# Gram matrices ahead of the query products, and four first products cut into slices inside an elimination recursion, in an eight-core audio block

**Profiler page.** One profiled execution on the slowest core, in us unless ns is written; L12 is line 12 of the kernel. 1 busy time (PEld: TensorE's weight loads), 2 busy tenths in 40 slices (PEclk: granted clock), 3 DMA queues, 4 the chain that ended last, 5 costly groups with the idle time before them and its releaser, 6 DMA issues.

```text
span 291.9 us, 6920 instructions; the slowest of 8 cores (290.4 to 291.9 us)
## 1 busy us (share of the span) xinstructions
PE 284.9 (98%) x2573; PEld 258.0 (88%) x2573; DVE 244.5 (84%) x566; ACT 221.8 (76%) x453; POOL 204.0 (70%) x247
## 2 busy tenths in 40 slices
PE   7999799999999999999999999999999999999995
PEld 2688668889989998998999999899899999889995
DVE  3566897999999997999999799999979935757894
ACT  2556759988879896887899688779687988947751
POOL 7483007899878998679997666788747770268884
PEclk9999669999999999999999999999999999999999
DMA  7933000000000000000000000000000000000002
GB/s 153 290 73 74 1 0 2 3 0 2 0 2 0 2 2 2 0 2 0 2 2 1 3 1 2 0 2 0 3 2 0 3 0 2 0 2 0 3 17 52
DMA packets 6517, 5.19 MB, mean 18 GB/s; under 512 B 4589, under 2 KB 5973, under 8 KB 6485
## 3 DMA queue, kind: packets, MB, share of 16 engines
q1 hardware_dynamic: 5753, 4.19, 5.8%
q10 hardware_dynamic: 732, 0.58, 0.8%
HBM read 3.24 MB, written 0.51 MB: 13 GB/s over the span
## 4 chain that ended last, share of the span: by engine, by line
PE 90%; ACT 6%; DVE 2%; issue 1%; DVEq 0%
PE ps L1161 42%; PE ps L1177 9%; PE ps L1064 7%; PE ps L1190 5%; PE ps L267 3%; PE ps L1245 2%; PE ps L1095 2%; PE ps L1104 2%; PE ps L1096 2%; PE ps L1126 1%; ACT Fh L1551 1%; PE ps L1057 1%; PE ps L1353 1%; ACT ps L1402 1%; PE ps L1134 1%
## 5 line engine op out<-in xcount | busy, mean ns | idle before, releaser
L1709 POOL TENSOR_TENSOR Fl<-fx,Fh 128x496 fp32r<-128x496 f32 x94 | 116.9, 1255 | 35.3 <-DVE Fh L1918 33.8
L1161 PE MATMUL ps<-fkh,Fh 128*124 128x248 f32 x384 | 71.2, 293 | 0.0
L1929 DVE SCALAR_TENSOR_TENSOR fx<-fg,mix,ps 128x496 f32<-128x496 f32 x94 | 67.8, 722 | 0.2
L1402 ACT ACTIVATE ps<-fq,mix 128x496 f32<-128x496 f32 x96 | 65.4, 684 | 0.7 <-DVE fx L1929 0.4
L1161 PE MATMUL ps<-fkh,Fl 128*124 128x248 f32 x384 | 65.2, 278 | 0.0
L1161 PE MATMUL ps<-fkl,Fh 128*124 128x248 f32 x384 | 64.7, 277 | 0.0
L1918 DVE TENSOR_REDUCE Fh<-fx 128x496 fp32r<-128x496 f32 x89 | 58.9, 662 | 0.0
L1481 ACT COPY probT<-ps 124x496 f32<-124x496 f32 x64 | 36.7, 574 | 27.1 <-PE ps L1177 26.8
L1161 PEld LDWEIGHTS ps<-fkh,Fh 128*124 128x124 f32 x384 | 54.0, 186 | 2.0 <-ACT Fh L1551 0.3
L1472 ACT ACTIVATE prob<-ps,nmax 124x248 f32<-124x248 f32 x128 | 52.5, 465 | 2.4 <-DVE nmax L2015 2.1
L2015 DVE TENSOR_REDUCE nmax<-ps 124x2 f32<-124x496 f32 x64 | 42.7, 667 | 13.3 <-PE ps L1161 13.1
(11 more groups left out here) (273 smaller groups left out, 493.6 us busy)
## 6 DMA issues: line engine op xcount, KB each, us to landing
xt<-in_x SPq DMA_DIRECT2D x3, 224.0 KB, 6.1
late<-in_late SPq DMA_DIRECT2D x1, 644.0 KB, 10.3
oT<-in_wall SPq DMA_DIRECT2D x1, 520.0 KB, 11.1
zs<-zh SPq DMA_DIRECT2D x8, 62.0 KB, 2.1
zs<-zl SPq DMA_DIRECT2D x8, 62.0 KB, 2.1
out_dram<-h_all SPq DMA_DIRECT2D x4, 112.0 KB
wf<-in_wf SPq DMA_DIRECT2D x1, 416.0 KB, 8.6
weights<-in_weights SPq DMA_DIRECT2D x1, 256.0 KB, 6.9
```

The costliest lines, as they stand in the source:

```text
L1161: mm = pe.matmul(dst, F_[:, u % 2, o, ft, b * N + t * NT:b * N + (t + 1) * NT], k_[:, par, ft, b * N:(b + 1) * N], start=n == 0, stop=n == ...
L1402: nc.scalar.activation(part(n), fq[:, (par + shift) % 2, ft, :], ACT.Copy, scale=mix[:, 0, ft, head:head + 1]).then_inc(part_ready, 1)
L1709: gp.tensor_tensor(Fl[:, u % 2, o, ft, :], fx[:, k % 4], Fh[:, u % 2, o, ft, :].bitcast(F32), ALU.subtract).then_inc(lo_ready, 1)
L1929: nv.scalar_tensor_tensor(out=mixed_tile(n), in0=fg[:, (par + shift) % 2, ft, :], scalar=mix[:, 1, ft, head:head + 1], in1=part(n), op0=AL ...
```

**Timings so far.**

| what | value |
|---|---|
| time, median of 3 runs | 316.92 us (295.3 to 325.21) |
| the profiled execution's own time | 293.67 us |
| its span, slowest core | 291.9 us (cores 290.4 to 291.9) |
| mean granted TensorE clock of the cores | 0.979 to 0.988 |
| PE busy | 284.9 us (98%) |
| VectorE, ScalarE, GpSimd busy | 244.5 (84%), 221.8 (76%), 204.0 us (70%) |
| HBM read, written | 3.24 MB, 0.51 MB |

**Computes.**

```python
xq, kq = ste_sign(x), ste_sign(kernel)                 # x: (64, 250, 128), kernel: (3, 128, 64)
y = conv_general_dilated(xq, kq, (1,), 'VALID') + bias  # (64, 248, 64)
h = (y - moving_mean) * rsqrt(moving_var + BN_EPS) + beta

z = layernorm(h)
q, k, v = split_heads(z @ w_qkv.T + b_qkv)             # 8 heads of 8 channels
qgr, _ = jnp.linalg.qr(q)
kgr, _ = jnp.linalg.qr(k)
attn_grass = einsum('bhnd,bhmd->bhnm', qgr, kgr) ** 2 * grassman_scale
dots = einsum('bhnd,bhmd->bhnm', q, k)
a = concatenate([dots * scale, dots ** 2 * riem_scale, attn_grass], axis=1)
a = softmax(mix_of_24_maps(batchnorm(a)))              # conv_w (8 x 24), conv_b
h = h + (a @ v).reshape(b, n, c) @ w_proj.T + b_proj

f = layernorm(h)
H = gelu(f @ W1 + b1)
h = h + chosen_expert(softmax(H @ Wg + bg), H @ Wd[e] + bd[e])
```

**Modification.**

- The first products T_Q2 to T_K3 are taken out of the front on TensorE; the front now has all four pairs' `turn_z` and `project` together, then the Grams, then T_Q1 and the gather. T_Q2, T_Q3, T_K1, T_K2, T_K3 come after the gather, and T_V after the tops.
- VectorE made four of them straight from PSUM with one instruction each ahead of the recursion. Now ScalarE evicts each with its bias (`keep_linear`), and VectorE multiplies in 6 slices each, 24 in all, of which 23 stand between dependent instructions of the recursion and one behind them.
- The low halves of the first expert weights and biases were two `rest` stages of TensorE with four evictions by ScalarE. GpSimd now copies the high parts after the front and subtracts in slot 3 of the last pair (`low_experts`).
- x of the third pair is loaded by SyncE's queue, ahead of the weights, where it was the last load of ScalarE's queue.
- `turn_x(1)` stands ahead of `conv(0)` and `turn_x(2)` ahead of `conv(1)`; the idle matmuls behind the first 16 of the front go from 21 to 12; those beside `m_products` from 7 to 9, five of them ahead of the wait for the last `rest`.
- The bias of the projection comes last in its sum; its low part, and the order of several small steps, move between engines.

```diff
                 load_x(sp, 1)
+                load_x(sp, 2)
                 load(sp, "weights")
...
+                def fill_front(n):
+
+                    for _ in range(n):
+                        pe.matmul(ps[:, X_BANK + 3, :], busy[:, 0:128], busy[:, 128:], start=True, stop=True)
...
-                        pe.wait_ge(qkb_low, 1)
                     pe.wait_ge(zl_ready, p + 1)
                     for b in range(2):
                         dst = ps[0:NT, Y_BANK + p, b * 4 * C:(b + 1) * 4 * C]
                         at = slice(b * NT, (b + 1) * NT)
-                        pe.matmul(dst, ones2[:], qkb[:], start=True, stop=False)
-                        pe.matmul(dst, zl[:, p, at], wqkh[:], start=False, stop=False)
+                        pe.matmul(dst, zl[:, p, at], wqkh[:], start=True, stop=False)
                         pe.matmul(dst, zh[:, p, at], wqkl[:], start=False, stop=False)
-                        mm = pe.matmul(dst, zh[:, p, at], wqkh[:], start=False, stop=True)
+                        pe.matmul(dst, zh[:, p, at], wqkh[:], start=False, stop=False)
+                        if p == b == 0:
+                            pe.wait_ge(pool_filled, 6)
+                            pe.wait_ge(qkb_low, 1)
+                        mm = pe.matmul(dst, ones2[:], qkb[:], start=False, stop=True)
...
                 turn_x(0)
-                keep_busy(8, 3)
+                keep_busy(3, 3)
+                turn_x(1)
+                keep_busy(1, 3)
                 conv(0)
-                turn_x(1)
-                keep_busy(3, 3)
                 turn_x(2)
                 conv(1)
+                keep_busy(1, 3)
                 turn_x(3)
                 conv(2)
-                keep_busy(3, 3)
+                keep_busy(2, 3)
+                conv(3)
+                fill_front(2)
                 turn_z(0)
-                conv(3)
-                keep_busy(2, 0)
+                fill_front(3)
                 turn_z(1)
                 project(0)
+                turn_z(2)
                 project(1)
+                turn_z(3)
                 grams(0)
-                for _ in range(5):
-                    pe.matmul(ps[:, X_BANK + 1, :], busy[:, 0:128], busy[:, 128:], start=True, stop=True)
-                project_q(0, T_Q1)
-                turn_z(2)
+                project(2)
+                project(3)
                 grams(1)
-                project_q(1, T_Q2)
-                turn_z(3)
-                project(2)
-                project_q(0, T_Q3)
-                project(3)
                 grams(2)
-                project_q(2, T_K1)
                 grams(3)
-                project_q(0, T_K2)
-                project_q(0, T_K3)
+                project_q(T_Q1)
                 gather()
 
-            def front_scalar(act, keep_q1, keep_k1):
+            def front_scalar(act, keep_q1):
...
                 channel_std()
                 keep_x(0)
                 keep_x(1)
+                keep_x(2)
                 high_wqk()
-                keep_x(2)
+                keep_x(3)
+                high_bias()
                 deviation(0)
-                high_bias()
-                keep_x(3)
                 deviation(1)
                 split_z(0)
+                deviation(2)
                 high_weights(Q_COLS)
                 split_z(1)
-                high_weights(KV_COLS)
-                deviation(2)
+                deviation(3)
+                split_z(2)
                 keep_qk(0)
+                split_z(3)
                 keep_qk(1)
                 mixing_roots()
-                deviation(3)
-                split_z(2)
-                split_z(3)
-                keep_q1()
+                high_weights(KV_COLS)
                 keep_qk(2)
                 keep_qk(3)
-                keep_k1()
+                keep_q1()
...
                 norm(1)
-                low_weights(slice(0, C), Q_COLS, HI_Q, POOL_Q_DONE)
+                low_bias()
                 center(2)
-                low_weights(slice(0, C), KV_COLS, HI_KV, POOL_KV_DONE)
                 norm(2)
                 center(3)
                 norm(3)
                 scale_factors()
                 twin_factor()
+                low_weights(slice(0, C), Q_COLS, HI_Q, POOL_Q_DONE)
                 mixing_products()
-
-            def front_vector(dve, product):
+                low_weights(slice(0, C), KV_COLS, HI_KV, POOL_KV_DONE)
...
                 signs(1)
+                signs(2)
                 features(0)
-                signs(2)
+                signs(3)
                 moment_sums(0)
-                signs(3)
                 mean_variance(0)
                 features(1)
                 inverse(0)
...
                 mean_variance(1)
                 features(2)
                 inverse(1)
-                low_bias()
-                split_z(0)
                 moment_sums(2)
                 mean_variance(2)
-                split_z(1)
+                split_z(0)
+                inverse(2)
                 features(3)
                 moment_sums(3)
-                inverse(2)
                 mean_variance(3)
+                split_z(1)
+                inverse(3)
+                split_z(2)
+                split_z(3)
                 own_blocks(0)
-                inverse(3)
                 inverses()
-                split_z(2)
                 own_blocks(1)
-                split_z(3)
-                product(T_Q2)
-                product(T_Q3)
                 own_blocks(2)
+                own_blocks(3)
                 shift()
-                own_blocks(3)
-                product(T_K2)
-                product(T_K3)
...
                         front_tensor(pe, product, gather)
+                        for k in (T_Q2, T_Q3, T_K1, T_K2, T_K3):
+                            product(k)
                         gather_tops()
+                        product(T_V)
                         pe.wait_ge(minus_ready, 1)
                         pe.wait_ge(qs_high, 1)
                         pe.wait_ge(side_free, PROLOGUE.index(T_K3) + 1)
                         rest(R_QS, ((128, 0, qa[:], qs[:]),))
-                        product(T_V)
-                        pe.wait_ge(expert_hi, 3)
+                        pe.wait_ge(expert_hi, 1)
                         pe.wait_ge(b_step, 1)
                         for n, (lo, hi) in enumerate(WALL_THIRDS):
                             rest(R_WALL + n, ((128, 0, packed["wall"][:, lo:hi], wlh_all[:, lo:hi]),))
-                        y_bias = cst["y_bias"][0:Y_LOW + 1]
-                        rest(R_Y, ((128, 0, cst["w1"], w1h[:]), (Y_LOW + 1, HID, y_bias[:, 0:Y_FIRST], y_parts[:, 0:Y_FIRST])))
-                        rest(R_Y + 1, ((Y_LOW + 1, 0, y_bias[:, Y_FIRST:], y_parts[:, Y_FIRST:]),))
+                        keep_busy(5, FILL_BANK)
                         pe.wait_ge(rest_free, RESTS_TAKEN[R_WALL + 2])
+                        m_products(M_BANK, 2 * H, ident[0:BH, 0:2 * H], wide_ready)
                         keep_busy(4, FILL_BANK)
-                        m_products(M_BANK, 2 * H, ident[0:BH, 0:2 * H], wide_ready)
-                        keep_busy(3, FILL_BANK)
                         product(T_G1)
                         keep_busy(1, FILL_BANK)
                         product(T_G2)
                         keep_busy(1, FILL_BANK + 1)
                         product(T_G3)
-                        pe.wait_ge(rest_free, RESTS_TAKEN[-1])
                         m_products(COMPACT_BANK, B, bmask[0:BH, 0:B], m_ready)
...
+                        def keep_linear(k):
+
+                            at, bias = LINEAR[k]
+                            keep_raw(k, fx[:, at, :], bias)
...
-                        y_row = slice(Y_LOW, Y_LOW + 1)
-
-                        front_scalar(act, lambda: keep_raw(T_Q1, qa[:], 0), lambda: keep_raw(T_K1, ka, FT))
-                        nc.scalar.copy(qs[:], qa[:]).then_inc(qs_high, 1)
+
+                        front_scalar(act, lambda: keep_raw(T_Q1, qa[:], 0))
+                        keep_linear(T_Q2)
+                        keep_linear(T_Q3)
+                        keep_raw(T_K1, ka, FT)
+                        keep_linear(T_K2)
+                        keep_linear(T_K3)
                         nc.scalar.activation(minus[:], ident, ACT.Copy, scale=-1.0).then_inc(minus_ready, 1)
-                        tile2(T_K1, kx[:, 0, :], ka)
-                        act.wait_ge(tile2_ready[T_K1], 1)
-                        high_k(0, 2)
-                        act.wait_ge(side_free, PROLOGUE.index(T_K2) + 1)
-                        high_k(1, 0)
-                        act.wait_ge(unit_row, 2)
-                        high_k(2, 1)
-                        nc.scalar.copy(w1h[:], cst["w1"]).then_inc(expert_hi, 1)
-                        nc.scalar.copy(y_parts[:], cst["y_bias"][0:Y_LOW + 1]).then_inc(expert_hi, 1)
-                        keep_rest(R_QS, qs[C:], slice(C, 128), tokens)
-
```

(119 more changed lines are left out.)

**After the run.** Run time stayed within half a per cent, down by 0.46%.

The changed kernel took 294.37 us (median of 7 runs, 294.02 to 294.91), the kernel before 295.37 us in the same comparison (median of 5 runs, 295.22 to 296.19). The ratio is 0.9954, 95% interval 0.9938 to 0.9971 (the quotient of the two medians, 0.9966, lies inside it): faster by 0.5%, a third of what was forecast.

What follows compares the result with a forecast made beforehand. TensorE was taken to bound the loop, with VectorE's recursion the last thing it waits for: 6 - 1.5 - 0.5 = 4 us off 293.67 us, about 290 us (1.4% less), range 286 to 316 us.

Steps and rivals of the forecast that it cites:

- TensorE bound behind the recursion: Loop behind the first 50 us: TensorE stays full, so a microsecond taken from the front comes off the end.
- The recursion would start 6 us earlier: Front: last variance near 16 us, about 7 us behind it, so recursion starts near 23 us instead of 29.04.
- The slices would cost 1.2 to 1.8 us: VectorE's recursion: 23 of 24 slices inside, 0.05 to 0.08 us exposed each; 1.5 us in the sum.
- the forecast's way to slower: Recursion and first slots: TensorE at half clock, late ScalarE evictions holding the slices; 297 us; chance of slower 0.11.
- GpSimd's work in the last pair: Low halves of expert weights cost GpSimd some 2 us there, up to 1 us counted; 0.5 us in the sum.

Runs made afterwards that it cites:

- the second comparison: The changed kernel once more, no edit, against the kernel before on another chip occasion: ratio 0.9942 (0.9879 to 1.0006), executions of 292.41 to 294.61 us.

**Why the prediction was right in direction and wrong in size.**

The forecast was 290 us, 1.4% less, from 6 us won in the front, 1.5 us spent on the slices and half a microsecond on GpSimd. The time fell by 0.5% (ratio 0.9954; the medians are 295.37 and 294.37 us). That it lies in the range of 286 to 316 us says little, as that was taken from the spread of the times before the change. **The main cause of the outcome:** the recursion starts only 2.8 us earlier instead of 6 (3.4 us in a second trace), since a list of TensorE's of 7.74 us follows a tile that GpSimd delivers late; so it ends only 2.1 us earlier (2.7 us in the second trace), and 1.1 us of that is taken back by TensorE's clock, which the change itself lets fall. With seven more idle matmuls to hold TensorE busy the kernel took 290.99 to 291.91 us, where the changed kernel took 292.41 to 294.61 us on that chip.

- **TensorE bound behind the recursion, so that a microsecond won there comes off the end: right as to the loop.** From the first `nmax` (VectorE's maximum of the first score tile) to the last, the lead over the kernel before stayed within 0.04 us in the second trace of the changed kernel (1.57 and 1.54 us). What is won ahead of the loop arrives at the end; what was won ahead of `m_products` does not all reach the loop.

- **The recursion would start 6 us earlier: the step that missed most. It starts 2.8 us earlier** (28.57 to 25.74 us; 3.4 us in a second trace of the changed kernel). The forecast let VectorE's list of variances decide, with the last one near 16 us, and added 7 us behind it. The last one stood at 17.4 us (16.9 us in the second trace), and 8.3 us lie behind it; but it is not the variance of the last pair that they wait for. What stands ahead is the normalised tile of the third pair, which GpSimd delivers at 17.9 us: its own list, with the low half of the bias newly on it for 0.73 us, leaves few gaps. Behind that tile TensorE works 7.74 us up to the recursion's start: a projection still owed to the second pair, both later pairs, the Grams, the first query product and the gather. The change shortened this stretch only from 8.36 to 7.74 us. Of the other 2.2 us, 0.9 us came from the tile, which GpSimd delivers earlier (it stood at 18.8 us), and 1.3 us from its transpose, which no longer waits behind a product and idle matmuls. When ScalarE's and VectorE's waits ahead of the first pair's normalisation were taken off, the recursion started at 25.03 us, no more than 0.15 us sooner than in the changed kernel's own second trace, and the time was no lower than the change itself gives; but GpSimd's first step had become 0.3 us longer there, so what those waits are worth by themselves stays open.

- **The slices would cost 1.2 to 1.8 us: too much. They cost 0.6 to 0.7 us.** The recursion grew from 15.39 to 16.01 us in the median, 0.03 us a slice, half of the least that was estimated. The rest of a slice's 0.24 us does not show in the recursion's length. Had the slices cost the 1.5 us of the sum, little would be left of the gain. Nor did evictions by ScalarE hold the slices up by more than this, as the forecast's way to slower had it.

- **GpSimd's work in the last pair, up to 1 us: wrong, it costs nothing.** The subtractions take 2.8 us on GpSimd, but the difference to the kernel before is the same, within 0.02 us, at the first and the last score tile of that pair.

- **The clock was named, but as the way to slower and not as a term of the sum: this is the omitted term, 1.1 to 1.2 us.** In the changed kernel TensorE's work on the low halves of `wall` and five idle matmuls end 0.7 to 2.4 us ahead of the recursion's first result, and the granted clock falls to half, the lower of its two levels (1.2 GHz), from about 42 us to 46 us. From the cast of the recursion's result to VectorE's T_G2 step (a feature of the third kind of score) it then takes 3.7 us, where it took 2.6 us. In one execution of the changed kernel, two cores kept the clock and took 2.6 us, a third lost it and took 4.1 us for the same instructions. With twelve idle matmuls in place of five, three cores had no gap and all kept the clock, and so did two of the other five; the median was 2.6 us again. Over all traces of both kernels and of the variants that keep the idle matmuls behind `m_products`, none of 17 cores without a gap lost the clock, and 32 of 39 with one did. The Trainium skill, "TensorE: Matmul & The Clock Gate", Part 1, says the same in kind: how busy the array has lately been sets whether its clock is halved; the traces agree. Which of the cores with a gap fall is not shown: some kept the clock behind 1.8 us, others lost it behind 0.8 us. Removing the six idle matmuls behind `m_products` made T_G2 0.7 us sooner but left the clock at half into the first scores, and the loop began 1.8 us later.

- **The metric sharpens this.** The time is that of the slowest of eight cores. In the kernel before, all eight took 2.6 us from the cast to T_G2 in one trace and six of eight in another; in the changed kernel they take 3.4 to 4.1 us, but for two cores of one trace, and the slowest is likely to be one of them. In one execution a core lost its clock at 11 us, in the front, and started the recursion 3.2 us behind the others: 294.61 us instead of 292.4 to 292.8 us. Single cores with such a mean clock (0.97) stand in the runs of the kernel before, too, so this is not shown to come from the fewer idle matmuls of the front.

- **Open:** in its first trace the changed kernel ran at a granted clock of 0.81 from 57.5 us on, for 5 us on cores 0 to 3 and 15 us on cores 4 to 7, and lost 1.2 us in the median. A second trace of the same kernel does not have it, nor does any of four variants of it, nor either of two traces of the kernel before. It hardly was an accident of one execution: in the seven executions of the changed kernel in that comparison, the mean clock of cores 4 to 7 is 0.971 to 0.976, where it is 0.979 to 0.984 in the four of the second comparison. The kernel before was also slower there (295.22 to 296.19 us, against 293.59 to 294.62 us for most runs of the second comparison). That speaks for the chip or the time of that comparison and not for the change, but no trace of the kernel before was taken there.

**What to carry to other kernels.**

Ask of a stage that is pulled forward not only which engine's list ends it, but which engine then has a list of its own behind the last input: here 7.74 us of TensorE's work followed the third of four tiles. Work cut into small slices and laid between dependent steps can be nearly free (0.03 us for a slice of 83 elements a partition). When the matmul work beside a long serial stage gets shorter, look for the gap it leaves at that stage's end: a standstill of 0.7 to 2.4 us cost 1.1 to 1.5 us afterwards, and seven idle matmuls that nothing waits for gave back 1.1 us of the kernel's time, though on three cores they outlasted the stage and held up its result.

**What was not expected of the hardware.**

- Whether a core's clock falls differs from core to core in one execution of one program. Of eight cores, two kept it in the second trace of the changed kernel, five with the longer filling. A look at one core's trace would have given 2.6 or 4.1 us for the same passage by chance.
- A third value of the granted clock, 0.81, stood on all cores of a die at once. The Trainium skill, "TensorE: Matmul & The Clock Gate", Part 1, names a peak-current limit at 13/16 of full clock for a whole die when three or more cores run dense matmuls, which fits the value and the fact that all four cores of a die show it for nearly the same time. It also says that the limit holds while the load lasts. Here it ended after 5 and 15 us with TensorE as busy as before, and seven other traces of these kernels, with all eight cores at work, show none; the measurement decides.
